# Additive attention: other query groups, another split of long rows, a later last product

## The edit

Three things change. (1) An instruction's 32 queries are neighbours: group u now holds queries 32(3-u) to 32(3-u)+31 of the block, and in the block's last pass the adds, the tanh and the scoring of group u stop at N - 32u keys. The rows of the scores are thereby permuted, and the mask and the last add read them through a permuted view. (2) The width of the ranges of a block with more than 2048 keys is another formula; the loop that cuts the ranges stays. (3) `attend` is in two parts: the transposes and all products but the last bank's after group 1 of the next pass, the last bank's product after group 2; the transpose of the attended rows goes after group 3. The mask is applied to the transposed last bank, ahead of its product, and not to the scores ahead of the transposes; the add of the attended rows goes behind the copies.

```diff
--- before.py
+++ after.py
@@ -1203,10 +1203,13 @@
 
                 return tanh[(4 * s.index + u) % 3]
 
+            def keys(s, u):
+                return s.N - 32 * u if s.last else s.N
+
         passes, banks = [], 0
         for blk in range(L // P):
             seen = P * (blk + 1)
-            half = seen if seen <= PASS else T * -(-seen // (2 * T))
+            half = seen if seen <= PASS else T * max(seen // (2 * T), -(-(seen - PASS) // T))
             for off in range(0, seen, half):
                 N = min(half, seen - off)
                 passes.append(Pass(blk, off, N, len(passes), banks, off + N == seen))
@@ -1245,10 +1248,11 @@
             e.wait_ge(g_rdy, of(b, NCH - 1, NCH))
 
 
-            def attend(a):
-                e.wait_ge(m_done, a.index + 1)
+            def attend(a, part):
                 n = len(a.banks)
-                for i in range(n + 1):
+                if part == 0:
+                    e.wait_ge(e_done, a.index + 1)
+                for i in range(n) if part == 0 else (n,):
                     if i < n:
                         x, z, m = a.banks[i]
                         since(e, t_sb, a.bank + x - (1 if z else 0))
@@ -1259,6 +1263,8 @@
                     if i >= 1:
                         x, z, m = a.banks[i - 1]
                         e.wait_ge(t_sb, a.bank + x + 1)
+                        if a.last and i == n:
+                            e.wait_ge(m_done, a.blk + 1)
                         if z == 0:
                             since(e, att_s, a.blk)
                         for y in range(m // P):
@@ -1277,16 +1283,18 @@
                 for u in range(4):
                     e.wait_ge(th_done, 4 * a.index + u + 1)
                     for x, z, n in a.banks:
+                        n = min(n, a.keys(u) - x * T)
                         for c in range(4):
-                            m = e.matmul(ps[32 * c:32 * c + 32, x, 0:n], w2pick[:, u, :],
+                            m = e.matmul(ps[32 * c:32 * c + 32, x, 0:n], w2pick[:, 3 - u, :],
                                          a.group(u)[:, c, x * T:x * T + n], start=(u == 0), stop=(u == 3))
                     m.then_inc(sc_mm, 1)
-                    if prev and u == 1:
-                        attend(prev)
-                    if prev and prev.last and u == 2:
+                    if prev and u in (1, 2):
+                        attend(prev, u - 1)
+                    if prev and prev.last and u == 3:
                         turn_out(prev.blk)
                 prev = a
-            attend(prev)
+            for part in range(2):
+                attend(prev, part)
             turn_out(prev.blk)
 
 
@@ -1314,7 +1322,7 @@
             for a in passes:
                 for u in range(4):
                     e.wait_ge(summed, 4 * (4 * a.index + u) + 4)
-                    t = a.group(u)[:, :, 0:a.N]
+                    t = a.group(u)[:, :, 0:a.keys(u)]
                     e.activation(t, t, ACT.Tanh).then_inc(th_done, 1)
                     if prev and u == 0:
                         exp(prev)
@@ -1340,8 +1348,8 @@
             def add_bias(a, u, parts=range(4)):
                 since(e, sc_mm, 4 * a.index + u - 2)
                 for c in parts:
-                    f = A16 * a.blk + 4 * c + u
-                    e.tensor_scalar(a.group(u)[:, c, 0:a.N], a_g[:, a.off:a.off + a.N], f_bias[:, f:f + 1], None, ALU.add).then_inc(summed, 1)
+                    f = A16 * a.blk + 4 * (3 - u) + c
+                    e.tensor_scalar(a.group(u)[:, c, 0:a.keys(u)], a_g[:, a.off:a.off + a.keys(u)], f_bias[:, f:f + 1], None, ALU.add).then_inc(summed, 1)
 
             e.wait_ge(tk_rdy, of(b, NCH - 1, NCH))
             e.wait_ge(f_red, of(b, NCH - 1, NCH))
@@ -1349,8 +1357,8 @@
 
             def add_attended(a):
                 e.wait_ge(at_ps, a.blk + 1)
-                xb = xT[:, a.row0:a.row0 + P]
-                e.tensor_tensor(xb, xb, ps[:, 7, 0:P], ALU.add).then_inc(at_add, 1)
+                xb = xT[:, a.row0:a.row0 + P].rearrange("p (g c s) -> p c g s", g=4, c=4)
+                e.tensor_tensor(xb, xb, ps[:, 7, 0:P].rearrange("p (c g s) -> p c g s", g=4, c=4), ALU.add).then_inc(at_add, 1)
 
             for u in range(4):
                 add_bias(passes[0], u)
@@ -1362,9 +1370,6 @@
                 for u in range(4):
                     if nx and u:
                         add_bias(nx, u)
-                    if turning and u == TURN_AT:
-                        add_attended(turning)
-                        turning = None
                 for x, z, n in a.banks:
                     e.wait_ge(t_ps, a.bank + x + 1)
                     since(e, o_mm, a.bank + x - 3)
@@ -1373,6 +1378,9 @@
                         add_bias(after, 0, [x])
                 if after:
                     add_bias(after, 0, range(len(a.banks), 4))
+                if turning:
+                    add_attended(turning)
+                    turning = None
                 if not a.last:
                     continue
                 e.wait_ge(o_mm, a.bank + len(a.banks))
@@ -1388,13 +1396,13 @@
 
         def pool_attn(e, b):
             for a in passes:
-                e.wait_ge(e_done, a.index + 1)
-                if a.last:
-                    d = scores[:, a.N - P:a.N]
-                    e.affine_select(out=d, in_=d, compare_op=ALU.is_gt, fill=0.0, base=0,
-                                    pattern=[[-1, P]], channel_multiplier=1).then_inc(m_done, 1)
-                else:
-                    e.nop().then_inc(m_done, 1)
+                if not a.last:
+                    continue
+                e.wait_ge(t_sb, a.bank + len(a.banks))
+                x, z, n = a.banks[-1]
+                d = scoresT[:, (z % 4) * T + n - P:(z % 4) * T + n].rearrange("p (c g s) -> p c g s", g=4, c=4)
+                e.affine_select(out=d, in_=d, compare_op=ALU.is_gt, fill=0.0, base=0,
+                                pattern=[[8, 4], [32, 4], [1, 8]], channel_multiplier=-1).then_inc(m_done, 1)
 
 
         B = batches
```

## The computation

```python
def _L2_attn_ref(x, W1, b1, w2, b2):
    h = x.shape[-1]
    f = jnp.einsum('bih,ha->bia', x, W1[:h])
    g = jnp.einsum('bjh,ha->bja', x, W1[h:])
    t = jnp.tanh(f[:, :, None, :] + g[:, None, :, :] + b1)
    scores = jnp.einsum('bija,a->bij', t, w2[:, 0]) + b2[0]
    n_seq = x.shape[1]
    flag = jnp.tril(jnp.ones((n_seq, n_seq), dtype=x.dtype), -1)[None, :, :]
    e = jnp.exp(scores) * flag
    denom = jnp.sum(e, axis=-1, keepdims=True) + 1e-10
    w = e / denom
    return jnp.einsum('bij,bjh->bih', w, x)
```

## Where the time went without the edit

| of the kernel before | value |
|---|---|
| time, median of 3 runs | 4547.49 us (4512.91 to 4591.37) |
| time of the profiled execution | 4533.4 us |
| its span (slowest core, core 5) | 4531.7 us |
| spans of the 8 cores | 4494.3 to 4531.7 us |
| PE / DVE / ACT / POOL busy, share of the span | 83% / 80% / 68% / 60% |
| tanh (L1318), ACT busy, two groups of rows | 620.5 + 315.2 us |
| exp (L1310), ACT busy | 66.4 us in 47 instructions |
| bias adds (L1344), DVE busy, two groups | 456.5 + 230.3 us |
| first and last bias add of the attention start at | 3125.4 and 4129.7 us |

### Its profile

How to read it: one execution, slowest core, us unless ns; L and a number is a source line. 1 busy time by engine, 2 the same in 40 slices (tenths; PEclk the granted TensorE clock), 3 DMA queues, 4 the chain that set the end, 5 groups by cost and what they waited for, 6 DMA issues and landing times. The chain is left out here.

```text
span 4531.7 us, 114867 instructions; the slowest of 8 cores (4494.3 to 4531.7 us)
## 1 busy us (share of the span) xinstructions
PE 3744.4 (83%) x49614; PEld 1935.7 (43%) x49614; DVE 3627.7 (80%) x3696; ACT 3092.8 (68%) x4132; POOL 2730.1 (60%) x1264
## 2 busy tenths in 40 slices
PE   5888888888988769899999888987777777777676
PEld 2545545544544235555555454533333333333323
DVE  5999999999987769999999999977877777774232
ACT  4666666666655556676676766757999999997242
POOL 3999999999996169999999999950000000000000
PEclk8999999999999989999999999999999998998777
DMA  4133134234231076666666666620000000002625
GB/s 106 49 81 81 53 82 81 54 79 81 52 81 53 19 107 122 134 115 129 125 118 137 111 132 126 116 72 1 1 1 1 1 1 1 1 1 85 219 70 163
DMA packets 330851, 344.43 MB, mean 76 GB/s; under 512 B 184388, under 2 KB 195542, under 8 KB 329960
## 3 DMA queue, kind: packets, MB, share of 16 engines
q1 hardware_dynamic: 330344, 337.08, 34.2%
HBM read 285.11 MB, written 9.96 MB: 65 GB/s over the span
## 5 line engine op out<-in xcount | busy, mean ns | idle before, releaser
L698 POOL TENSOR_TENSOR arena<-xT,arena 128x1024 f32<-128x1024 f32 x1024 | 2391.6, 2385 | 109.3 <-DVE xT L638 90.2
L638 DVE TENSOR_TENSOR_SCAN xT<-arena,ps 128x512 f32<-128x512 f32 x1792 | 2135.4, 1259 | 166.4 <-issue 98.2
L566 ACT ACTIVATE arena<-arena,na 128x512 f32<-128x512 f32 x2048 | 1363.9, 710 | 194.1 <-DMA arena<-arena 102.6
L402 PE MATMUL ps<-arena 64*64 64x128 f32 x32768 | 1125.6, 277 | 209.5 <-DVE xT L638 164.0
L402 PEld LDWEIGHTS ps<-arena 64*64 64x64 f32 x32768 | 904.5, 134 | 717.8 <-DVE xT L638 360.2
L436 PE MATMUL ps<-arena,pair 128*64 128x512 f32 x4096 | 1015.3, 617 | 102.3 <-POOL arena L698 100.9
L1394 POOL TENSOR_SCALAR_AFFINE_SELECT arena<-arena 128x128 f32<-128x128 f32 x32 | 21.6, 674 | 1113.6 <-ACT arena L1310 1113.6
L544 ACT ACTIVATE arena<-xT 128x2 f32<-128x2 f32 x896 | 182.7, 204 | 727.6 <-DVE xT L638 724.0
L1318 ACT ACTIVATE arena<-arena 128x6144 f32<-128x6144 f32 (+15 forms) x128 | 620.5, 4883 | 17.9 <-DVE arena L1344 17.9
L1344 DVE TENSOR_SCALAR arena<-VY,arena 128x2048 f32<-128x2048 f32 (+15 forms) x512 | 456.5, 946 | 129.0 <-PE ps L1281 123.5
L436 PEld LDWEIGHTS ps<-arena,pair 128*64 128x64 f32 x4096 | 252.8, 138 | 574.7 <-issue 405.7
(11 more groups left out here) (212 smaller groups left out, 2860.3 us busy)
## 6 DMA issues: line engine op xcount, KB each, us to landing
arena<-c_rows_dram SPq DMA_DIRECT2D x512, 256.0 KB, 4.5
arena<-b_diagonals_dram SPq DMA_DIRECT2D x160, 512.0 KB, 6.2
arena<-arena SPq DMA_DIRECT2D x160, 256.0 KB, 7.4
arena<-in_u_dram SPq DMA_DIRECT2D x33, 1024.0 KB, 12.9
VY<-in_u_dram SPq DMA_DIRECT2D x15, 1024.0 KB, 13.8
arena<-in_u_dram SPq DMA_DIRECT2D x11, 512.0 KB, 10.6
b_diagonals_dram<-arena SPq DMA_DIRECT2D x2, 2048.0 KB, 12.6
VY<-in_u_dram SPq DMA_DIRECT2D x5, 512.0 KB, 12.0
```

Of the source, the lines that this page charges most:

```text
L402: m = e.matmul(ps[HP * u:HP * u + HP, bank + r, P * tb:P * tb + P], duT[HP * r:HP * r + HP, st.it % 2, tb, HP * g:HP * g + HP], dg[HP * r: ...
L566: e.activation(a_ring[j // 2 % NAG][:, x], turned(d) if st.turn_b else d, ACT.Exp, scale=w["na"][:, st.kw, g, q:q + 1]).then_inc(a_ready, 1)
L638: e.tensor_tensor_scan(H[:, 2 * (i % NHS) + x, :], a_ring[i % NAG][:, x], turned(b) if st.turn_b else b, first, ALU.mult, ALU.add).then_in ...
L698: e.tensor_tensor(G[:, 2 * (i % NGS):2 * (i % NGS) + 2, :], H[:, 2 * (i % NHS):2 * (i % NHS) + 2, :], c, ALU.mult).then_inc(g_done, 1)
```

## Forecast, written ahead of the run

ScalarE was taken to set the pace, so only its work and gaps count. Terms of -20.5, +11 and +17 us summed to +8 us; the forecast was 4553 us, range 4510 to 4590, with 0.95 for within 2%.

## On the chip

Slower: a run takes 0.85% more time than it did.

| | kernel before | changed kernel |
|---|---|---|
| time, median of 20 runs each | 4535.08 us | 4567.86 us |
| ratio of the times | 1 | 1.0085, 95% interval 1.0062 to 1.0107 |
| span of the profiled execution | 4531.7 us | 4547.5 us |

The change made the kernel slower, by 0.85% or about 38 us. In some executions the cores of one die (0 to 3 or 4 to 7) or of both show a lower granted clock and take longer; the ratio is of the other executions, so it is not the quotient of the two medians, and traces are compared on cores without it.

What follows compares the result with a forecast made beforehand.

Steps and rivals of the forecast that it cites:

- Its sum: Whole kernel: -20.5 us of tanh, +11 us of added passes and +17 us of gaps make +8 us, within the scatter.
- Its rival: Added passes: each stalls all four of its groups and the next pass's, 9 us apiece, about 4645 us; chance 0.03.
- 24,576 fewer tanh columns save some 20.5 us: Last pass of each of 32 blocks: 768 fewer tanh columns at 0.84 ns each, plus about 0.2 us fixed per instruction.
- Eleven more passes cost 55 x 0.2 = 11 us fixed: Blocks with 2176 to 2944 and 3200 to 3584 keys: each added pass has four tanh and one exp, 0.2 us fixed each.
- The gaps grow by 17 us, from 23 to 40 in the long blocks: After the eleven short passes: ScalarE waits for adds queued behind VectorE's copies and for scoring, 40 us against 23 before.
- The 5 to 6 us forecast for the first: Rest of 128 keys: copies and four adds face only 1.2 us of tanh; the gap falls to nothing near 640 keys.
- The later last product changes only gaps under 1 us: Last bank's product, placed later: changes only gaps under 1 us; no term in the sum.

## Looking back

### Why the prediction was right in direction and small in size

The prediction said 4553 us, against 4547.49 before: no change that can be seen. Its sum is +8 us, which gives 4555.5 and not 4553. Measured were +0.85% (0.62 to 1.07), about 38 us, of which the trace shows 30.4 in the attention. The time of 4567.86 us lies in the range that was given, 4510 to 4590, but by the range's width: the sum missed most of the loss. Its rival, over 2% slower by 9 us of stalls for each added pass, priced these stalls alone (4547 + 99 is its "about 4645"); with its own other terms, -20.5 and +11, it comes to 4637, just under 2%. The added stalls measured about 3.4 us a pass.

**The main cause.** The new width formula does not give two ranges: cut by the unchanged loop, eleven blocks get a third, short one of 128 to 896 keys. With the old formula back and all else of the change kept, the attention took 1009.5 us instead of 1048.6 and blocks 16 to 27 522.5 instead of 563.1; with exactly two ranges it took 995.3, and the whole kernel was 0.52% (0.36 to 0.68) faster than before. In a short range ScalarE has too little tanh to cover what must pass between two wide groups: scores, transposes, two or three copies of 0.69 us, and four bias adds of 0.7 to 1.0 us. TensorE's lower clock is not what makes these waits: of ScalarE's 57.9 us of waits in the eleven blocks, 2.5 fall in stretches in which the granted clock was 0.50, and all waits with such a stretch in them or in the 3 us ahead come to 5.7.

Term by term, with what the traces gave (lengths less waits are ScalarE's own work, including the small spaces between its instructions):

- *24,576 fewer tanh columns save some 20.5 us.* Right as work: with the old widths ScalarE's work in the attention fell from 986.1 to 966.2 us, 19.9 less. But that attention, with the later product and the moved mask in it too, got only 8.6 us shorter, as its waits rose by 11.3 us, half of them (5.7) in blocks 0 to 7. The prediction counted the saving as if it all lay on the path. How much of the 11.3 us comes from tanh that became shorter, and how much from the later product and the mask, was not separated.
- *Eleven more passes cost 55 x 0.2 = 11 us fixed.* Too large: from the old widths to the new, ScalarE's work rose from 966.2 to 973.6 us, 7.4. The 0.2 us is what an instruction's duration holds beyond its columns, but the next one starts 0.1 us before it ends: tanh of 4096 columns last 3.61 us and start 3.51 apart. The Trainium skill, "ScalarE: Activation LUTs", section "What ACT_TABLE_LOAD costs", states 186 ns plus 0.833 ns a column for an instruction without pointer operands, and an overlap of about 93 ns between neighbours. The trace agrees, with about 0.2 us, 0.83 ns and 0.1 us.
- *The gaps grow by 17 us, from 23 to 40 in the long blocks.* This is the step that failed most. The level of before was nearly right: 20.4 us in the eleven blocks, where 23 had been read from two stretches that are not quite these blocks. The level after was 57.9, so the growth was 37.5 us and not 17. For the seven blocks with 1024-key ranges the gaps fall as was described, but from a higher start and not to nothing: by the length of the rest, from 128 to 896 keys, 8.8, 5.9, 4.5, 3.4, 2.3, 1.3 and 1.7 us. The 5 to 6 us forecast for the first are its wait for adds, 5.6; the wait ahead of the exp, 3.2 of the 8.8, was named but is not in that estimate. At 640 keys, where nothing was forecast, 2.3 us are left. And for the four blocks with 1536-key ranges it let the gap shrink with the rest; it stays at 8.7, 7.4, 7.2 and 6.7. There a third copy, adds of 1.0 us and 2.8 us of scores for each wide group stand against the same short tanh; that this is why is read from the timeline and was not tested apart.
- *The later last product changes only gaps under 1 us.* Not so as it was put: done at once behind the new mask, the product holds TensorE 41.5 us for GpSimd and, in the trace, the attention takes 12.9 us more. The later place hides the mask's new place. It has a price of its own: in a short range the product of 1.16 us stands ahead of the scores that the exp waits for. What the two are worth together against the old mask was not measured.

So the sum was -19.9 + 7.4 + 43.0 = +30.5 us, where -20.5 + 11 + 17 = +8 was forecast. The waits alone were 26 us off; the two parts of them are the 11.3 us that came with the rest of the change, and the short ranges' own 31.7 (43.3 us of waits with the old widths, 75.0 with the new), where 17 had been put for both.

That VectorE's queue holds up ScalarE behind a short range was tested on its copies: with the 26 copies ahead of the short ranges cut to one column, the waits for adds there fell from 42.6 to 29.7 us, about 0.5 for each copy, and those for scoring hardly moved. That the adds themselves and the transposes make up the rest is read from the timeline. What was not settled is why blocks 0 to 7 wait 12.3 us instead of 6.1. It is not the widths (11.8 with the old ones). The later product, with the turning and the add that go with it, is a part: with these put back the waits were 10.5, and 2.6 instead of 5.6 in blocks 4 to 7.

### What to carry to other kernels

When a formula for a tile size is changed, write out the sizes that the loop behind it makes: a rest of one tile costs a whole pass's fixed path, here 3 to 9 us of idle ScalarE for 128 to 512 keys. In a pipeline that is busy on one engine, compare for each stage the shortest piece of work on that engine with the serial latency of what the others must do meanwhile; a mean busy share of 75% on these others says nothing about it. Work taken from the bounding engine need not come back as time: with the old widths ScalarE had 19.9 us less work, and the attention was 8.6 us shorter.

### What the runs showed of the hardware

- Behind a gap of 4.46 us TensorE's 16 scoring instructions took 3.64 us instead of 1.92: the windows view of the changed kernel shows the granted clock at 0.95 up to the gap's end and at 0.50, the 1.2 GHz level, behind it.

```profile
3412.00:3419.00 7.00, 2.70 (x32) 2.25 (x32) 7.00 (x12) 3.60 (x2) 0.00 (x0) 0.95 0.00 0
3419.00:3423.00 4.00, 3.67 (x20) 0.76 (x24) 1.67 (x3) 4.00 (x4) 0.00 (x0) 0.50 0.00 0
```

  It cost ScalarE nothing here, as tanh of 3.61 us ran beside it without a gap. The Trainium skill, "TensorE: Matmul & The Clock Gate", section "Part 1: The HAM clock gate", states that an idle TensorE falls to half its clock, 1.2 GHz. The trace agrees, with 0.50 behind 4.46 us without a matmul. Over the attention, from the first tanh to the end of the last exp, the stretches at the lower level grew from 159 us before to 210 after (mean of the cores).
- GpSimd's mask of 128x128 took a median of 0.96 us on the permuted view, from 0.63 on the plain one.
